# A normalised block written in place instead of copied by GpSimd

### What does this kernel compute?

```python
x = _layernorm(x + L0(x, adj))   # 3 rounds of v = mlp(adj @ u); u = mlp(adj @ v); returns the last v
x = _layernorm(x + L1(x, adj))   # (A_norm @ x) @ W.T + b, A_norm = d^-1/2 (adj + I) d^-1/2, rows
x = _layernorm(x + L2(x, adj))   # relu(A_norm @ (x @ W) + b)
x = _layernorm(x + L3(x, adj))   # (adj.T @ x) / column sums of adj
```

### What was edited?

VectorE writes the normalised block straight into its columns of `x_res`. `normed_n`, GpSimd's 24 copies, its small signal additions and both waits on `saved` are gone. ScalarE, VectorE and the output store read `x_res` where they read `normed_n`. GpSimd keeps the `x_bias` addition of `CONV_1` and the store of `HYPER`. The core of the diff:

```diff
-            nc.gpsimd.memset(normed_n[:, 0:1], 0.0).then_inc(saved, 1)
-            for sweep in range(KINDS.index(MLP_LAST), len(KINDS)):
+            for sweep in (KINDS.index(CONV_1), KINDS.index(HYPER)):
...
                     if KINDS[sweep] == CONV_1:
-
                         pool.wait_ge(normed, tail)
-                        pool.wait_ge(saved, tail + 1)
                         nc.gpsimd.tensor_tensor(x_bias[:], x_res[:, cols(out_block)],
                                                 b_conv[:, 0:TILES, :].rearrange("p t f -> p (t f)"),
                                                 ALU.add).then_inc(x_bias_ready, 1)
-                    pool.wait_ge(normed, tail + 1)
-                    if KINDS[sweep] == CONV_1:
-
-                        nc.gpsimd.tensor_tensor(pool_scratch[:], ones[:], ones[:], ALU.add)
-                    if KINDS[sweep] != HYPER:
-                        nc.gpsimd.tensor_copy(x_res[:, cols(out_block)], normed_n[:]).then_inc(saved, 1)
                     else:
+                        pool.wait_ge(normed, tail + 1)
                         pool.dma_start(out[ds(out_block, 1), :, :].rearrange("o p n -> (o p) n"),
-                                       normed_n[:]).then_inc(out_stored, 16)
-
-                        pool.wait_ge(out_stored, 16 * (i + 1))
-                        nc.gpsimd.tensor_tensor(pool_scratch[:], ones[:], ones[:], ALU.add).then_inc(saved, 1)
+                                       x_res[:, cols(out_block)]).then_inc(out_stored, 16)
...
                     if kind != MLP_LAST:
                         dve.wait_ge(natural_done, e + 1)
-
-                        dve.wait_ge(saved, norm_tail + 1)
...
                     wait_own()
-
-                    dve.wait_ge(saved, norm_tail + 1)
                     rstd_made = nc.vector.reciprocal(rstd[:], better_root[:])
...
-                        done = nc.vector.tensor_scalar(normed_n[:, tile(c)], sum_n[:, tile(c)],
+                        done = nc.vector.tensor_scalar(x_res[:, ds(where * BLOCK + c * P, P)], sum_n[:, tile(c)],
                                                        moments[:, c, 0:1], rstd[:, c:c + 1],
                                                        ALU.subtract, ALU.mult)
...
-                        done = nc.vector.scalar_tensor_tensor(low[:, here], normed_n[:, tile(c)], scale_in[:, c:c + 1],
+                        done = nc.vector.scalar_tensor_tensor(low[:, here], x_res[:, here], scale_in[:, c:c + 1],
                                                               high[:, here].bitcast(f32), ALU.mult, ALU.subtract)
```

More of the change, by code:

```diff
@@ L232, in gnn_stack @@
         x_bias = sb("x_bias", [P, BLOCK])
-        normed_n = sb("normed_n", [P, BLOCK])
         stats = sb("stats", [P, TILES, 6])
@@ L270, in gnn_stack @@
         ones = sb("ones", [P, 1])
-        pool_scratch = sb("pool_scratch", [P, 1])
         acc = bank_pair("acc")
@@ L307, in gnn_stack @@
         normed = sem("normed")
-        saved = sem("saved")
         vector_step = sem("vector_step")
@@ L478, in tail_step @@
                     if kind == CONV_2:
-                        nc.scalar.activation(target[:, cols(tail.out)], normed_n[:],
+                        nc.scalar.activation(target[:, cols(tail.out)], x_res[:, cols(tail.out)],
                                              ACT.Copy).then_inc(u_hi_ready, 1)
@@ L483, in tail_step @@
                     for c in range(TILES):
-                        done = nc.scalar.activation(target[:, ds(tail.out * BLOCK + c * P, P)], normed_n[:, tile(c)],
+                        done = nc.scalar.activation(target[:, ds(tail.out * BLOCK + c * P, P)],
+                                                    x_res[:, ds(tail.out * BLOCK + c * P, P)],
                                                     ACT.Copy, scale=scale_in[:, c:c + 1])
@@ L675, in tail_step @@
                     if kind in (MLP_U, CONV_2):
-                        source = act_n if kind == MLP_U else normed_n
-                        nc.vector.tensor_tensor(low[:, cols(where)], source[:], high[:, cols(where)].bitcast(f32),
+                        source = act_n[:] if kind == MLP_U else x_res[:, cols(where)]
+                        nc.vector.tensor_tensor(low[:, cols(where)], source, high[:, cols(where)].bitcast(f32),
                                                 ALU.subtract).then_inc(u_ready, 1)
```

### What does the profiler show before the change?

One profiled execution on the slowest core, in us unless ns is written; L12 is line 12 of the kernel. 1 busy time (PEld: TensorE's weight loads), 2 busy tenths in 40 slices (PEclk: granted clock), 3 DMA queues, 4 the chain that ended last, 5 costly groups with the idle time before them and its releaser, 6 DMA issues.

```text
span 1640.0 us, 18771 instructions
## 1 busy us (share of the span) xinstructions
PE 1579.0 (96%) x6976; PEld 1261.8 (77%) x6976; DVE 1397.0 (85%) x2011; ACT 1049.9 (64%) x1581; POOL 110.0 (7%) x63
## 2 busy tenths in 40 slices
PE   6999999999999999999999999978999999999997
PEld 4788887788877877777788688866888767777775
DVE  6888888888878888898886987689777899999997
ACT  5776666766666566765665565556555667767675
POOL 0000000000000000000000110012010124410001
PEclk9999999999999999999998999999999999999999
DMA  9996667866778666876665767757667789889995
GB/s 365 333 339 238 247 231 270 295 234 234 248 280 282 234 222 243 301 261 233 241 245 203 260 233 251 255 208 256 234 240 247 261 284 346 324 325 372 347 371 215
DMA packets 63084, 443.08 MB, mean 270 GB/s; under 512 B 7184, under 2 KB 7952, under 8 KB 9744
## 3 DMA queue, kind: packets, MB, share of 16 engines
q1 hardware_dynamic: 61056, 438.33, 74.5%
q0 software_dynamic: 640, 2.10, 0.3%
q10 hardware_dynamic: 1296, 1.44, 0.3%
HBM read 439.75 MB, written 2.10 MB: 269 GB/s over the span
## 4 chain that ended last, share of the span: by engine, by line
PE 72%; DVE 20%; DMA 4%; ACT 2%; issue 1%; ACTq 0%; SPq 0%; DVEq 0%; POOL 0%; POOLq 0%
PE acc L849 17%; PE acc L851 16%; PE acc L850 16%; DVE mat_lo L566 13%; PE part L849 5%; PE part L851 5%; PE part L850 5%; PE dense L783 4%; DMA raw<-stream 4%; PE natural L798 2%; ACT mat_hi L427 1%; DVE normed_n L665 1%; DVE stats L638 1%; DVE u_lo L683 1%; DVE sum_n L621 1%
## 5 line engine op out<-in xcount | busy, mean ns | idle before, releaser
L566 DVE TENSOR_TENSOR mat_lo<-raw,mat_hi 128x1024 fp32r<-128x1024 f32 x832 | 1000.0, 1228 | 212.1 <-ACT mat_hi L427 187.3
L427 ACT ACTIVATE mat_hi<-raw 128x1024 fp32r<-128x1024 f32 x704 | 731.7, 1056 | 272.4 <-PE part L851 117.5
L849 PE MATMUL acc<-mat_hi,u_hi 128*128 128x512 f32 x1664 | 699.4, 420 | 42.2 <-DVE mat_lo L566 32.2
L851 PE MATMUL acc<-mat_hi,u_lo 128*128 128x512 f32 x1664 | 653.1, 392 | 0.0
L850 PE MATMUL acc<-mat_lo,u_hi 128*128 128x512 f32 x1664 | 652.5, 392 | 0.0
L849 PEld LDWEIGHTS acc<-mat_hi,u_hi 128*128 128x128 f32 x1664 | 315.0, 189 | 150.6 <-DVE mat_lo L566 51.5
L850 PEld LDWEIGHTS acc<-mat_lo,u_hi 128*128 128x128 f32 x1664 | 315.3, 190 | 77.0 <-issue 19.0
L851 PEld LDWEIGHTS acc<-mat_hi,u_lo 128*128 128x128 f32 x1664 | 314.4, 189 | 68.3
L434 ACT ACTIVATE mat_hi<-raw 128x512 fp32r<-128x512 f32 x256 | 159.3, 624 | 100.7 <-PE part L851 89.2
L578 DVE TENSOR_TENSOR row_sums<-row_sums,raw 128x512 f32<-128x512 f32 x256 | 176.3, 689 | 4.4
L403 POOL COPY x_res<-normed_n 128x512 f32<-128x512 f32 x24 | 74.8, 3116 | 1169.4 <-DVE normed_n L665 1169.4
(11 more groups left out here) (82 smaller groups left out, 637.4 us busy)
## 6 DMA issues: line engine op xcount, KB each, us to landing
raw<-stream SPq DMA_DIRECT2D x416, 1024.0 KB, 4.9
x_res<-stream SPq DMA_DIRECT2D x8, 256.0 KB, 10.9
out_blocks<-normed_n POOLq DMA_DIRECT2D x8, 256.0 KB, 5.1
w<-weights ACTq DMA_DIRECT2D x1, 512.0 KB, 9.0
b_last<-last_biases ACTq DMA_DIRECT2D x1, 512.0 KB, 12.7
b_conv<-conv_biases ACTq DMA_DIRECT2D x5, 64.0 KB, 16.6
ident<-constants ACTq DMA_DIRECT2D x1, 64.0 KB, 10.8
b_mlp<-mlp_biases ACTq DMA_DIRECT2D x1, 2.0 KB, 7.2
```

The lines of the kernel that those rows point to most:

```text
L427: nc.scalar.activation(mat_hi[:, k % SPLIT_SLOTS, :], raw[:, slot, start:start + GRANULE], ACT.Copy).then_inc(hi_done, 1)
L566: nc.vector.tensor_tensor(mat_lo[:, k % SPLIT_SLOTS, :], raw[:, slot, start:start + GRANULE], mat_hi[:, k % SPLIT_SLOTS, :].bitcast(f32), ...
L849: nc.tensor.matmul(target, u_hi[parity][:, tile(jt)], hi, start=start, stop=False)
L851: done = nc.tensor.matmul(target, u_lo[parity][:, tile(jt)], hi, start=False, stop=stop)
```

### What were the times without the change?

| what | before |
|---|---|
| time, median of three runs (lowest to highest) | 1638.98 us (1636.89 to 1640.29) |
| the profiled execution: its own time, its span | 1641.75 us, 1640.0 us |
| TensorE matmul busy | 1579.0 us (96%) |
| VectorE busy | 1397.0 us (85%) |
| ScalarE busy | 1049.9 us (64%) |
| GpSimd busy | 110.0 us (7%), 63 instructions |
| the chain that ended last, by engine | PE 72%, DVE 20%, DMA 4%, ACT 2% |

### What was expected?

VectorE was taken to bound the layer-norm sweeps' first turns, TensorE the long turns. Eight times 0.35 us (2.8) plus 0.18 made about 3.0 us, cut to 2.5 for load waits: 1636.3 us, between 1632.0 and 1640.0.

### Did it help?

Change in run time: -0.16%.

The changed kernel takes 1636.83 us (median of 19 runs, 1633.59 to 1640.59), the kernel before 1639.23 us (19 runs, 1636.89 to 1643.95). The ratio is 0.9984, with a 95% interval of 0.9976 to 0.9992: about 2.6 us less (the medians lie 2.4 apart), with the interval at 1.3 to 3.9 us.

What follows compares the result with a forecast made beforehand.

Steps and rivals of the forecast that it cites:

- within 0.2%: Whole kernel: time within 0.2% of the kernel before, chance 0.55; faster by more 0.38, slower by more 0.07.
- That the waits on `saved` gave nothing: Layer-norm sweeps, from about 895 us: VectorE never waits for GpSimd, so removing its two waits gives nothing by itself.
- 0.35 us for each copy in a short turn: First turns of layer-norm sweeps: four u_lo take 1.49 us beside a copy, 1.14 without, so each copy costs 0.35 us.
- The first convolution: Three blocks at 0.35 us each; u_lo's 2.53 us gives back only the copy's share, as the x_bias addition stays.
- The second convolution: Some three blocks there, each giving back the copy's 0.35 us, as in the other sweeps.
- The long turns give nothing: Remaining blocks stand in long turns that TensorE bounds, with slack for a VectorE stall.
- The way to slower: Earlier x_bias addition meets mat_lo that TensorE awaits: VectorE stalls 1.0 us more in each of eight blocks, about 1644 us.
- The half microsecond that was taken off for waits behind loads: Some gain is lost in waits for the loads, so 2.5 us is taken, not about 3.0 us.
- the 0.18 us behind the last store: Behind the last store: a GpSimd instruction of 0.18 us goes away.

### Why was the prediction right?

Forecast were 1636.3 us, within 0.2% likeliest, a gain of 2.5 us. Measured were 1636.83 us and a gain of about 2.6 us (ratio 0.9984, interval 0.9976 to 0.9992). From the time before, 1638.98 us, a gain of 2.5 us gives 1636.5 and not 1636.3; nothing hangs on the difference.

**The main cause.** GpSimd's copies held up VectorE's u_lo instructions. In the short turns, where VectorE has no slack, the four u_lo of a block took 1.49 us with a copy and 1.13 us without. From the first normalised block to the start of the last sweep, the profiled kernel before lost 3.51 us on the changed one. With the copies alone put back into the changed kernel, u_lo was at 1.49 us again and 2.69 us of the 3.51 were lost again (1638.42 us); with four copies for one, u_lo took 2.72 us and the kernel 1655.38 us. The Trainium skill, "SBUF — State Buffer", section "Who interferes with whom", says that a VectorE instruction with two SBUF inputs contends with a GpSimd instruction that reads SBUF, that one of them has the shared ports for the whole instruction and that the other blocks. The traces agree so far: a copy that runs in 0.61 us stood 2.68 us while two mat_lo ran.

**That the waits on `saved` gave nothing: right.** With both waits and GpSimd's signals put back and no copies, the kernel took 1636.76 us, and its profile stayed within about 0.1 us of the changed one up to the start of the last sweep.

**0.35 us for each copy in a short turn: right.** In the last MLP sweep two blocks gave 0.38 and 0.36 us, the forecast 0.70 for both.

**The first convolution: too small.** Three times 0.35 us were forecast, 1.05; it gave 1.74. Three blocks gave 0.34, 0.35 and 0.32 us. A fourth, the first of the sweep, was left out and gave 0.73: there the x_bias addition had stood behind the copy and run into u_lo, which took 1.69 us. Released earlier, it runs in 1.34 us in which VectorE waits for ScalarE anyway, and u_lo takes 1.14, which is 0.55 of the 0.73 us. The forecast treated the earlier release as a risk and not as a gain.

**The second convolution: too large.** Three times 0.35 us were forecast, 1.05. The kernel before lost 0.62 us there, and with the copies put back alone it was 0.03. In that run three of the copies stood 4.4 us, until VectorE had an instruction with only one SBUF input, and four stood 10.1 us, until it had nothing to do; these cost nothing. The step that was wrong took the price of the short turns over to a sweep in which the copy meets other instructions.

**The last sweep: left out.** The copy of the second convolution's last block runs in the first turn of the last sweep. It got in ahead of a mat_lo, which took 1.63 us in place of 1.22, and the kernel before lost 0.43 us there. Counted with the copies put back alone, the last MLP sweep, the two convolutions and the start of the last sweep gave 0.70, 1.56, 0.03 and 0.40 us, 2.69 in all, and the forecast had 2.8 in all: the sum came out by luck, because two terms that were too small made up for one that was too large.

**The long turns give nothing: right for two sweeps.** In those of the last MLP sweep and the first convolution the kernel before and the changed one stay within 0.04 us of each other, and with four copies, where u_lo loses 1.6 us in each block, the time does not move over the last three blocks of the MLP sweep. TensorE sets the pace: in the long turns of the first convolution it is busy for 143.0 of 143 us. In the second convolution VectorE has no such slack, and with four copies its long turns lose 0.8 us each.

**The way to slower: did not come.** GpSimd's x_bias addition, released earlier, still costs u_lo 1.04 us in three blocks, as it did before. Without the addition the kernel took 1633.74 us, so about 3 us are left in the changed kernel; in the profile part of that is TensorE's clock, which stayed at 1.00 behind a shorter wait for VectorE.

**What stays open.** The half microsecond that was taken off for waits behind loads, and the 0.18 us behind the last store, were not measured apart from the scatter of the last sweep, in which single profiles differ by up to 3.5 us whether they have copies or not. About a quarter of a microsecond that the kernel before lost late in the second convolution has no cause shown.

### What carries over to other kernels?

What a GpSimd copy costs does not stand in its busy time nor in anyone's waits: look for the same VectorE instruction with two durations, and for what ran beside the longer one. Count the difference only where VectorE has no slack, and look up stage by stage which VectorE instructions the copy meets. A GpSimd instruction that must stay is best released where VectorE is waiting for something else. Where TensorE waits for VectorE, see in the profile whether its granted clock falls behind the wait: a stall of VectorE can be paid a second time there.

### What did the runs show of the hardware?

Long instructions of VectorE in a row can keep GpSimd out: a copy of 0.61 us stood 4.42 us behind two mat_lo, a u_lo and another mat_lo, although it had been released before three of them started, and up to 10.1 us elsewhere. Behind the mat_lo pair of the last MLP sweep, ahead of four short u_lo, it got in every time. But it is no firm rule: in the first turn of the last sweep a copy got in behind one mat_lo and a u_lo, ahead of the next mat_lo. What lets it in stays open. The Trainium skill, "SBUF — State Buffer", section "Who interferes with whom", says that issue order decides who blocks; by these rows, having been released first is not enough for GpSimd.

A GpSimd instruction costs VectorE less than its own duration: 0.36 us for a first copy of 0.61, 0.41 for each further one, and 1.04 for an addition of 1.26. An addition of 128 elements in all cost u_lo nothing in the short turns (1.13 us with it and without).

A wait of TensorE for VectorE can cost its clock: behind a wait of 1.91 us the granted clock was 0.50 from 1138 to 1140 us, and the same work took 1.57 us longer than behind a wait of 0.86 us, where the granted clock stayed at 1.00.
